# Conv values in four column strips from a second copy of ctx, then transposed; PE adds five masks of sixteen instead of four

**Trace summary.** The page is one execution under the profiler, slowest core; times in us unless marked ns, Lnnn a source line. Parts: engine busy times, 40 slices in busy tenths (PEclk is TensorE's granted clock), DMA queues, the critical chain, the costliest instruction groups (busy, mean ns, idle before and its releaser), DMA issues.

```text
span 585.9 us, 16787 instructions; the slowest of 8 cores (581.1 to 585.9 us)
## 1 busy us (share of the span) xinstructions
PE 534.8 (91%) x5994; PEld 438.0 (75%) x5994; DVE 456.9 (78%) x1762; ACT 403.5 (69%) x808; POOL 357.1 (61%) x574
## 2 busy tenths in 40 slices
PE   7879999899999899898999989888999889999996
PEld 6767777677777777676777768677878767889896
DVE  6669888798989878889898898756777867665766
ACT  4237686777777787777887967867776789644530
POOL 3325688968677786877688868767584445331212
PEclk9989999999999999999999999999999999999999
DMA  5553554744344357776858486677947861043022
GB/s 145 146 110 86 131 139 122 196 133 120 99 111 124 96 146 184 167 179 187 204 165 185 140 212 115 175 181 222 199 130 163 225 210 59 6 141 109 2 71 73
DMA packets 140011, 82.17 MB, mean 140 GB/s; under 512 B 10088, under 2 KB 139672, under 8 KB 139928
## 3 DMA queue, kind: packets, MB, share of 16 engines
q1 hardware_dynamic: 137688, 79.91, 52.7%
q10 hardware_dynamic: 2240, 1.19, 0.9%
HBM read 27.69 MB, written 14.69 MB: 72 GB/s over the span
## 4 chain that ended last, share of the span: by engine, by line
PE 55%; DVE 16%; POOL 10%; ACT 7%; issue 6%; DMA 4%; SPq 1%; ACTq 0%; DVEq 0%; POOLq 0%
PE bank L1271 7%; PE bank L1254 7%; PE bank L1197 6%; DVE junk L1600 6%; PE bank L1142 6%; PE bank L1179 5%; PE bank L1099 4%; PE bank L1116 4%; PE bank L1096 4%; DVE bank L1612 3%; PE bank L1122 3%; POOL parts L1794 2%; POOL yproj L1790 2%; ACT probs L1385 2%; PE bank L1238 2%
## 5 line engine op out<-in xcount | busy, mean ns | idle before, releaser
L1385 ACT ACTIVATE probs<-bank 128x512 f32<-128x512 f32 x256 | 152.2, 600 | 57.7 <-DVE bank L1612 44.4
L1600 DVE CUSTOM_DVE_ANT_0 junk<-bank,mask 128x256 bf16<-128x256 f32 (+1 forms) x512 | 153.3, 350 | 16.2 <-PE bank L1142 15.3
L1826 POOL TENSOR_TENSOR rstd<-moments,minus_half 128x1 f32<-128x1 f32 x80 | 47.1, 589 | 90.5 <-DVE moments L1696 86.8
L1612 DVE TENSOR_TENSOR bank<-bank,mask0t 128x512 f32<-128x512 f32 x96 | 66.1, 695 | 15.3 <-PE bank L1179 14.9
L1197 PE MATMUL bank<-probs,vals 128*17 128x128 f32 x2048 | 68.4, 274 | 1.5 <-ACT probs L1385 1.5
L1790 POOL TENSOR_TENSOR yproj<-yproj,parts 128x512 f32<-128x512 f32 x46 | 53.4, 1161 | 22.2 <-ACT parts L1346 21.8
L1794 POOL TENSOR_TENSOR parts<-yproj,parts 128x512 bf16<-128x512 f32 x46 | 53.5, 1165 | 12.9 <-ACT parts L1446 10.5
L1197 PEld LDWEIGHTS bank<-probs,vals 128*17 128x17 f32 x2048 | 50.6, 97 | 8.5 <-issue 2.3
L1142 PE MATMUL bank<-k_stack,q_stack 96*128 96x128 bf16 (+1 forms) x512 | 46.9, 220 | 9.9 <-DVE max_parts L1600 5.5
L1179 PE MATMUL bank<-q_stack 99*128 99x128 bf16 x512 | 50.5, 221 | 2.1 <-DMA q_stack<-max_rows 1.9
L1591 DVE TENSOR_REDUCE max_parts<-bank 128x4 f32<-128x512 f32 x64 | 42.1, 684 | 11.0 <-PE bank L1142 10.6
(11 more groups left out here) (182 smaller groups left out, 1448.4 us busy)
## 6 DMA issues: line engine op xcount, KB each, us to landing
q_stack<-parts SPq DMA_DIRECT2D x134, 128.0 KB
k_stack<-parts SPq DMA_DIRECT2D x96, 128.0 KB
q_stack<-parts SPq DMA_DIRECT2D x96, 64.0 KB
rows_o<-resid SPq DMA_DIRECT2D x8, 512.0 KB, 3.4
cols_o<-y_t SPq DMA_DIRECT2D x16, 256.0 KB, 3.1
xin<-cols_o SPq DMA_DIRECT2D x16, 256.0 KB, 4.5
resid<-rows_o SPq DMA_DIRECT2D x8, 512.0 KB, 4.7
x_pad<-in_x SPq DMA_DIRECT2D x8, 256.0 KB, 3.7
```

The source lines that it names most:

```text
L1385: nc.scalar.activation(probs[:, i % RING, :], tbank[i % 2][:, :], ACT.Exp).then_inc(att_exp, 1)
L1600: ins = nc.vector.tensor_tensor_reduce(out=junk[:, i % 2, cols], in0=sbank[i % 2][:, cols], in1=mask, scale=1.0, scalar=LOWEST, op0=ALU.ad ...
L1612: nc.vector.tensor_tensor(bank, bank, mask.unsqueeze(1).to_broadcast([P, 4, P]), ALU.add).then_inc(att_masked, 1)
L1826: nc.gpsimd.tensor_tensor(r, var, c["minus_half"][:, :], ALU.pow).then_inc(rstd_done, 1)
```

**Timings so far.**

| what | value |
|---|---|
| median of 3 runs | 588.99 us (586.82 to 589.06) |
| span of the profiled execution, slowest core | 585.9 us |
| spans of the eight cores | 581.1 to 585.9 us |
| busy: PE, DVE, ACT, POOL | 91%, 78%, 69%, 61% |
| chain that ended last: PE, DVE, POOL, ACT, issue, DMA | 55%, 16%, 10%, 7%, 6%, 4% |
| DMA traffic of the core | 82.17 MB, mean 140 GB/s |
| busy from 110 to 140 us (inside the conv units): PE, DVE, ACT | 28.84, 26.09, 23.34 us |

**Task.**

```python
def _gconv(x, w):            # kernel 3, reflect padding, 8 groups of 16 channels
    xp = jnp.pad(x, ((0, 0), (0, 0), (1, 1)), mode='reflect')
    return conv_general_dilated(xp, w, window_strides=(1,), padding='VALID', feature_group_count=8)
qh, kh, vh = (_gconv(t, w).reshape(B, 8, 16, L) for t, w in ((q, wq), (ctx, wk), (ctx, wv)))
scores = einsum("bhdl,bhdm->bhlm", qh, kh) / sqrt(8) - 1e9 * mask
att = softmax(scores)
o = einsum("bhlm,bhdm->blhd", att, vh).reshape(B, L, C)
y = layernorm(o + swapaxes(q, 1, 2)) * gamma + beta
```

**Change tried.** Values of a conv unit are made from a second copy of ctx, `ctx_cols`, which the host lays out with the three taps side by side: 96 rows (3 taps x 2 heads x 16 channels), 4 pairs of heads, 512 tokens, 786 KB a unit. Four matmuls of 512 columns, one for each pair, write four strips of 32 partitions of one bank. ScalarE copies the bank to `v_cols`, PE transposes it in four pieces, and ScalarE copies it to `vals`. The copy of ctx is loaded by `load_columns`, one buffer for all units, one iteration ahead of its use. PE also adds the mask of attend 8. Loads of x wait for a project step rather than for the values. Many waits in front of one instruction change their order, in all engines and phases; two are shown.

```diff
+PAIRS = 4
+ROWS = 3 * 2 * D
-        pe_masks=(4, 12, 14, 15),
+        pe_masks=(4, 8, 12, 14, 15),
-        work=[((0,), 'values', 1, 0),
-              ((1,), 'values', 1, 1),
+        work=[((1,), 'values', 1, 0),
+              ((2,), 'values', 1, 1),
-        queue=['fill1_0', 'load_c', 'fill1_1', 'load_x', 'store', 'store_turned', 'load_next', 'load_constants',
+        queue=['fill1_0', 'load_c', 'fill1_1', 'load_x', 'load_columns', 'store', 'store_turned', 'load_next', 'load_constants',
         start_queue=['fill1_0', 'fill1_1', 'load_c', 'store', 'load_x', 'load_next', 'store_turned',
-                     'load_constants', 'fill0_0', 'load_x_ffn', 'load_resid', 'fill0_1'],
+                     'load_constants', 'fill0_0', 'load_x_ffn', 'load_columns', 'load_resid', 'fill0_1'],
...
+            def load_columns(u):
+                if u.u:
+                    sp.wait_ge(work_mm, banks.count(units[u.u - 1], "values", 0))
+                sp.dma_start(c_cols[0:ROWS, :, :], io["ctx_cols"][u.u]).then_inc(cols_in, 16)
...
+                    elif step == "load_columns" and ahead2 and ahead2.phase.conv:
+                        load_columns(ahead2)
...
                     if n == 0 and u.u >= 2:
-                        sp.wait_ge(work_mm, banks.count(units[u.u - 2], "values", VSTEPS - 1))
+                        sp.wait_ge(work_mm, banks.count(units[u.u - 2], "project", 1))
...
+            def value_columns(u, bank, piece, pieces):
+                cols = slice(TOK * piece // pieces, TOK * (piece + 1) // pieces)
+                for pair in range(PAIRS):
+                    mm = nc.tensor.matmul(bank[32 * pair:32 * (pair + 1), cols], c["conv"]["v"][:, pair, :],
+                                          c_cols[0:ROWS, pair, cols], start=True, stop=True,
+                                          tile_position=(0, 32 * pair))
+                return mm
...
+                if p.conv and i == 0:
+                    if piece == 0:
+                        pe.wait_ge(cols_in, 16 * (u.u + 1))
+                    ...
+                    mm = value_columns(u, bank, piece, pieces)
+                elif p.conv:
+                    if piece == 0:
+                        pe.wait_ge(work_out, banks.count(u, "values", 0))
+                    for j in range(TILES * piece // pieces, TILES * (piece + 1) // pieces):
+                        mm = nc.tensor.transpose(bank[:, j * P:(j + 1) * P], v_cols[:, j * P:(j + 1) * P], c["ident"][:, :])
...
-                    if p.conv:
-                        for tap in range(3):
-                            at = j * P + tap
-                            mm = nc.tensor.matmul(bank[:, j * P:(j + 1) * P], c_pad[:, u.par, i, at:at + P],
-                                                  c["conv"]["v"][:, tap, :], start=(tap == 0), stop=(tap == 2))
...
             def value_out(u, i, bank):
+                if u.phase.conv and i == 0:
+                    nc.scalar.activation(v_cols[:, :], bank[:, :], ACT.Copy).then_inc(work_out, 1)
+                    return
...
             def pv_tile(u, j):
+                n = tile(u, j)
+                pe.wait_ge(att_exp, CHUNKS * u.u + 4 * j + 4)
+                if n:
+                    pe.wait_ge(heads_done, n)
                 if j == 0:
                     pe.wait_ge(work_out, banks.count(u, "values", VSTEPS - 1))
-                n = tile(u, j)
-                if n:
-                    pe.wait_ge(heads_done, n)
-                pe.wait_ge(att_exp, CHUNKS * u.u + 4 * j + 4)
...
             def merge(u, j):
                 n, H = tile(u, j), u.phase.H
+                dve.wait_ge(recip_done, n + 1)
                 if u.phase.conv and n >= 2:
                     dve.wait_ge(z_done, n - 1)
-                dve.wait_ge(recip_done, n + 1)
...
+def _shifted(a):
+    L = a.shape[2]
+    padded = a[:, :, [1, *range(L), L - 2]]
+    taps = np.stack([padded[:, :, tap:tap + L] for tap in range(3)])
+    return taps.reshape(3, -1, 2, 4, 32, L).transpose(1, 0, 4, 3, 2, 5).reshape(-1, 96, 4, 2 * L)
...
-    nc = bacc.Bacc("TRN2", target_bir_lowering=False, num_devices=1)
+    nc = bacc.Bacc("TRN2", target_bir_lowering=False, num_devices=1, dynamic_dma_scratch_size=8192)
```

More of the change, by code:

```diff
@@ L37 @@
 WARM_AT_ATTENDS = {CHUNKS * 2 + 12: 8, CHUNKS * 10: 14, CHUNKS * 11: 20}
-WARM_AT_TURNS = {}
 MID_ON_DVE_FROM = 2
@@ L355, in __init__ @@
     def __init__(self, units):
-        uses = sorted(((CHUNKS * u.u + at[-1], u.u, n, u, [CHUNKS * u.u + a for a in at], what, step)
-                       for u in units for n, (at, what, step) in enumerate(u.work)), key=lambda use: use[0:3])
+        uses = sorted(((CHUNKS * u.u + at[-1], not self.in_columns(u, what, step), u.u, n, u, [CHUNKS * u.u + a for a in at], what, step)
+                       for u in units for n, (at, what, step) in enumerate(u.work)), key=lambda use: use[0:4])
         self.at, self.by_slot = {}, {}
-        for i, (_, _, _, u, slots, what, step) in enumerate(uses):
+        for i, (_, _, _, _, u, slots, what, step) in enumerate(uses):
             self.at[u.u, what, step] = i
@@ L364, in __init__, with in_columns @@
                 self.by_slot.setdefault(slot, []).append((u, what, step, piece, len(slots)))
+    def in_columns(self, u, what, step):
+        return u.phase.conv and (what, step) == ("values", 0)
     def bank(self, u, what, step):
@@ L415, in constants @@
     c.update(mask1=mask1, mask1t=mask1t, mha1_wo=mha1_wo, mha1_bo=rows["mha1_bo"])
-    carry = c["carry"] = {}
+    carry = c["carry"] = {"c_cols": make(attention_scope, "c_cols", [P, PAIRS, TOK])}
     def shared(name, shape, dt=F32):
@@ L474, in constants @@
     rows.update({n: make(first_scope, n, [P, L]) for n in ("mha2_bo", "ffn_b2")})
-    conv = c["conv"] = {n: make(first_scope, f"conv_{n}", [P, 3, P]) for n in "qkv"}
+    conv = c["conv"] = {n: make(first_scope, f"conv_{n}", [P, 3, P]) for n in "qk"}
+    conv["v"] = make(first_scope, "conv_v", [ROWS, PAIRS, 2 * D])
     mask0, mask0t = (make(first_scope, n, [P, LT, L]) for n in ("mask0", "mask0t"))
@@ L480, in constants @@
     g0, b0 = make(first_scope, "g0", [P, P]), make(first_scope, "b0", [P, P])
-    taps = {n: make(first_scope, f"taps_{n}", [P, 3, D]) for n in "qkv"}
-    group_of = make(first_scope, "group_of", [P, P // D])
+    taps = {n: make(first_scope, f"taps_{n}", [P, 3, D]) for n in "qk"}
+    taps["v"] = make(first_scope, "taps_v", [ROWS, PAIRS, D])
+    group_of, pair_of = make(first_scope, "group_of", [P, P // D]), make(first_scope, "pair_of", [ROWS, 2])
+    carry["v_cols"] = make(first_scope, "v_cols", [P, TOK])
     conv_parts = [make(first_scope, f"conv_{n}_parts", [P, 2, 3, P], F32R) for n in "qk"]
@@ L511, in constants @@
     taps_in = {n: sem(f"taps_{n}_in") for n in "qkv"}
+    PAIRED = 8
+    c["v_expanded"] = PAIRED + 1
     IDENT, IDENTB, MINUS_HALF, PAD_ZERO = 3, 4, 7, 8
@@ L530, in load_taps @@
         for n in "qkv":
-            act.dma_start(taps[n][:, :, :], io[f"conv_{n}"].rearrange("g i t o -> (g i) t o")).then_inc(taps_in[n], 16)
+            act.dma_start(taps[n][:, :, :], io[f"conv_{n}"]).then_inc(taps_in[n], 16)
     def load_masks(sp):
@@ L585, in expand_taps @@
         dve.wait_ge(taps_in[n], 16)
+        if n == "v":
+            nc.vector.tensor_reduce(pair_of[:, :], group_of[0:ROWS, :].rearrange("p (t g) -> p g t", g=2),
+                                    op=ALU.add, axis=mybir.AxisListType.X).then_inc(expanded, 1)
+            dve.wait_ge(expanded, PAIRED)
+            shape = [ROWS, PAIRS, 2, D]
+            nc.vector.tensor_tensor(conv[n][:, :, :].rearrange("p c (g o) -> p c g o", g=2),
+                                    taps[n][:, :, :].unsqueeze(2).to_broadcast(shape),
+                                    pair_of[:, :].unsqueeze(1).unsqueeze(3).to_broadcast(shape), ALU.mult
+                                    ).then_inc(expanded, 1)
+            return
         for tap in range(3):
-            out = conv[n][:, tap, :].rearrange("p (g o) -> p g o" if n == "v" else "p (o g) -> p g o", o=D)
+            out = conv[n][:, tap, :].rearrange("p (o g) -> p g o", o=D)
             nc.vector.tensor_tensor(out, taps[n][:, tap, :].unsqueeze(1).to_broadcast([P, P // D, D]),
@@ L698, in layers @@
     carry = c["carry"]
-    x_pad, c_pad, x_parts, xin, x_rounded, cin, c_even = (carry[n] for n in (
-        "x_pad", "c_pad", "x_parts", "xin", "x_rounded", "cin", "c_even"))
+    x_pad, c_pad, c_cols, v_cols, x_parts, xin, x_rounded, cin, c_even = (carry[n] for n in (
+        "x_pad", "c_pad", "c_cols", "v_cols", "x_parts", "xin", "x_rounded", "cin", "c_even"))
     yproj, parts, resid, q_stack, k_stack, vals, junk, units_row = (carry[n] for n in (
@@ L720, in layers @@
     xin_ld, c_ld, resid_ld, stored = pair("xin_ld"), sem("c_ld"), pair("resid_ld"), pair("stored")
-    padded, resid_ready = sem("padded"), sem("resid_ready")
+    padded, resid_ready, cols_in = sem("padded"), sem("resid_ready"), sem("cols_in")
```

(106 more changed lines are left out.)

**Effect.** The kernel now needs 2.2% more time.

| | before | after |
|---|---|---|
| median of 5 runs | 588.99 us | 602.13 us (600.60 to 602.61) |
| after / before | | 1.0223, 95% interval 1.0202 to 1.0244 |
| spans of the eight cores in the profiled execution | 581.1 to 585.9 us | 595.5 to 600.3 us |
| mean granted clock of the cores | 0.995 to 1.000 | 0.975 to 0.981 |

What follows compares the result with a forecast made beforehand. The prediction took PE to bound the conv units: 589.0 us, less 5 for six steady iterations, less 2 at the second unit, plus 3.5 at the start, gives 585.5 us, 80% range 580 to 592.

Steps and rivals of the forecast that it cites:

- The cost of the start: Before the first scores: columns land about 4 us late, partly hidden by the wait for the maximum's DMA; 3.5 us lost.
- The transfer: First unit's columns, 786 KB behind the stack fills: land about 4 us after PE could use them; 256 KB takes 3.7 us.
- The second unit: At the second unit, whose old values also stood in the chain: about 2 us gained.
- The forecast's own worst case: Second unit's load delays the maximum's DMA 3.5 us, full 4 us lost before scores, ScalarE round trip 1 us a unit: about 593 us.
- The saving on PE: Conv units: column matmuls 1.00 us and transposes 0.46 replace values of 2.92; saves about 1.46 us a unit, fifth mask costs 0.73.
- From PE's saving to the time: Six steady-state iterations that make values: net 0.8 us gained in each, 5 us in all.
- the copy of the columns: Conv units, new ScalarE round trip between column matmuls and transposes: stalls PE by 0.3 us a unit.
- The mask off VectorE: Late in each conv unit: the fifth mask takes 0.70 us from VectorE, of which 0.4 us counts as gained.
- The order of the waits: The reordered waits were counted as nothing.

**Why the prediction was wrong.**

**Main cause.** The changed kernel took 602.13 us instead of 588.99 because the ctx columns of the first conv unit, 786 KB, are issued behind its stack fills. PE stood still for 7.61 us waiting for them (7.5 to 9.1 us on the eight cores) and then ran at a granted clock of 0.50. With this one DMA issued ahead of the fills, and nothing else altered, the kernel took 592.67 us: 9.5 of the 13.1 us came back.

**The cost of the start (forecast: 3.5 us).** This is the step that failed. The mechanism was named, first columns behind the fills and a wait in front of the scores, but the forecast took 3.7 us for 256 KB as a guide and put 786 KB about 4 us too late. It then hid a part of that behind the later wait for the maximum's rows, 12 KB that the first attend needs. Measured in the mean of the cores, the first score came 10.4 us later (21.94 to 32.39), and the first exp of the second unit (unit 1) 16.4 us later. An exp is ScalarE's exponential of one attend's scores, 16 a unit. One term was too small and two were missing:
- The transfer. The columns were issued at 16.55 us, just when PE had nothing else to do, so they came late by their whole landing time: 7.6 us instead of 4. The DMA engines were full (share 0.94 and 0.99) and moved about 1.9 MB from 16 to 24 us (4 us at 230 and 4 us at 257 GB/s), more than twice the load itself. The forecast did not price what was in flight beside it.
- The clock. While PE idled, its granted clock fell to 0.50, and the column matmuls took 1.94 us instead of 1.04, the next nine projection matmuls 4.19 instead of 2.37. With PE kept busy by 130 spare matmuls through most of the wait the time fell by 4.0 us, to 598.09. This is about the least that the clock cost, as it still fell on two of the eight cores there, and on all eight in the later wait for the maximum's rows. The Trainium skill, "TensorE: Matmul & The Clock Gate", section on the HAM clock gate, says that the array's clock follows its recent activity and is 1.2 GHz when idle; the trace agrees: the clock fell from 1.00 to 0.50 within the 7.61 us of idleness.
- The second unit. The forecast gave it a gain of 2 us, as its old values stood in the chain. Its 786 KB cost more. In the changed kernel they were issued 0.35 us before the maximum's rows, and PE waited 3.7 to 5.5 us for these rows where it had waited at most 1.9 us, so this wait hid nothing. With only the first load moved, PE waited 4.97 us for it and the stretch from unit 0 to unit 1 grew by 5.9 us; with it moved ahead of the fills too, the attend waited 4.27 us for the maximum's rows, and the kernel took 592.46 us, no less. The forecast's own worst case, 593 us, had this flood in it, and even that was 9 us short.

**The saving on PE (forecast: 1.46 us a unit, less 0.73 for the mask).** Right as a count of work, within 0.2 us. The four-strip matmuls took 1.04 us against 1.00 forecast, the transposes 0.63 against 0.46, the mask 0.73. Between the first exps of unit 1 and unit 7 PE was busy 140.5 us instead of 144.2 (mean of the cores). The Trainium skill, "TensorEngine Tiling (Array Packing)", section "The Solution", has the array reconfigured into independent tiles for small operands; the trace agrees. Four matmuls of 512 columns (eight instructions) took 1.04 us; at the pace of the old 128-column ones, 1.39 / 12 = 0.12 us each, four of 512 columns one after another would take about 1.9 us (an estimate).

**From PE's saving to the time (forecast: 5 us faster over six iterations).** Wrong. The same stretch got 1.0 us longer, 154.70 against 153.73. The forecast read "PE back to back in the chain" as a bound of PE alone. Most of the 1.0 us is the clock: on six of eight cores of the changed kernel it fell to 0.50 for a while in this stretch, and they took 155.0 us in the mean, the two others 153.8; before, it fell on none. But at full clock nothing was gained either. The waits of one core with only the first load moved early, between the first exps of units 1 and 7, show where the saving went (engine, with PEld for PE's weight loads, and line, what it waited for, us in total, times, longest); the kernel before first, then that run. L1175 is the mask in the kernel before; L1179 and L1221 are the attends, before and after:

```profile
PEld bank L1175 <- ACT probs L1385: 4.5, 9, 0.8
...
PEld bank L1179 <- ACT probs L1385: 3.3, 11, 0.9
...
PE bank L1175 <- ACT probs L1385: 2.1, 4, 0.5
```

```profile
PEld bank L1221 <- ACT probs L1440: 12.3, 14, 1.6
...
PE bank L1221 <- ACT probs L1440: 5.9, 9, 1.5
...
PE bank L1154 <- ACT v_cols L1411: 2.9, 6, 0.8
```

PE waits longer for ScalarE's exps (matmuls 5.9 us instead of 2.1), and the transposes wait 2.9 us for the copy of the columns (forecast 0.3 us a unit, measured 0.48). The values stand between the first and the fourth exp of a unit, and these three steps took 4.5 us before and after, though PE had 1.25 us less to do for them (1.04 + 0.63 against 1.39 + 1.53).

Two choices of the change cost a part of the saving. The value steps had been moved one slot later: with both loads early and these steps put back, the stretch took 152.1 to 153.0 us on the seven cores at full clock, against 153.8 to 154.0 without that, and the clock fell on one core instead of four. The fifth mask: with both loads early and four masks on PE it took 152.1 us on the two cores at full clock, while the clock fell on the six others. At full clock the two are worth 1.5 and 1.8 us of this stretch. The kernel times, 591.49 and 591.75 against 592.46 us, are too close to tell apart by their intervals. The kernel with both put back was not tried. What is left of the 4 us that PE saved is missing still, so the loop of attend, mask and exp over three engines is the likely bound, which no run showed by itself.

**The mask off VectorE (forecast: 0.4 us a unit gained).** Wrong in sign as far as is seen. With four masks the kernel took 591.75 us, with five 592.46, both with the columns early, and the overlapping intervals leave them equal. But from the eighth to the eleventh exp of a unit, around the moved mask, it took 5.56 us with five masks, 5.25 with four and 5.21 before: the mask on PE costs about 0.3 us a unit there.

**The order of the waits (forecast: nothing).** Probably missed in the kernel's favour. With the old order the kernel with early columns took 596.26 us instead of 592.46, ratios to before 1.0112 (1.0065 to 1.0159) and 1.0059 (1.0032 to 1.0087), on two chips. It may have hidden some of the loss: the stretch from unit 12 to 15, where nothing else was changed, took 86.5 us instead of 88.1, and 87.5 with the old order. But it took 87.6 us as well with the new order and four masks, so this stretch alone does not show it.

What stays open: which part of the loop holds the conv units at 154 us, and what the columns would bring if the second unit's load cost nothing. A kernel that keeps the old values for the first two units was not tried, and neither the later wait of the x loads nor the DMA scratch size was tested alone.

**What to carry to other kernels.**

Price a new load in the pipeline's prologue by all bytes in flight in front of its first user, and look for idle slots of the issuing queue before the fills. Here the queue issued nothing from about 5.5 to 9.6 us, and one DMA's place in it was worth 9.5 us of 600. If the engine that then waits is TensorE, add the slower matmuls after the wait, which cost at least about 4 us here. Work taken from the busiest engine is gained only if the engines that it hands over to are also ahead; 3.7 us less of PE's busy time here came back as waits, for ScalarE above all, and as a lower clock on six of eight cores.

Compare a stretch core by core with the granted clock beside it. In the mean of the cores the value steps put back in their old slots seemed worth 1.3 us, with one core at 160.2 us; the seven cores at full clock agree within 0.9 us and give 1.5.

**What the runs showed of the hardware.**

- Full DMA engines delay what is issued on another engine's queue. With both column loads ahead of the fills the 12 KB of maximum rows were issued on ScalarE's queue at 30.27 us, the DMA share was 1.01 from 32 to 36 us, and PE could use them at 37.73, after a wait of 4.27 us. In the kernel before they were issued at 30.76 us, with a share of 0.45 from 32 to 36 us, and used at 34.29 (the same core). The Trainium skill, "DMA: Bandwidth & Descriptors", section "Queues, rings and completion order", says that each DMA engine takes turns between its queues by the packet; no run here shows how the turns fell.
- The granted clock of TensorE can fall in the middle of steady work. From unit 1 to unit 7 it fell to 0.50 for a while on six of eight cores of the changed kernel, on one of them right behind a wait of 1.47 us for an exp. In the kernel before it fell on none.
- The order of waits in front of one instruction is worth measuring. With the wait that ends last put first the kernel was probably 2 to 4 us faster, over all stages, though the same work was done in the same order.
